# Plain fp32 in place of products of parts in the self-attention and the queries of a decoder layer, with the orders of the prologue redone

### What does this kernel compute?

```python
def _L0_attn_ref(x, Wq, Wk, Wv):                       # x (b, 256, 256), one head
    q, k, v = (jnp.einsum('btd,od->bto', x, W) for W in (Wq, Wk, Wv))
    weights = jax.nn.softmax(jnp.einsum('bqd,bkd->bqk', q, k) / 16, axis=-1)
    return jnp.einsum('bqk,bkd->bqd', weights, v)

def _L0_xattn_ref(q, k, v, mask, wq, wk, wv, wo):      # 16 heads of 16
    ...                                                # query, key_, value = projections, by head
    query, key_ = apply_rope(query, cos, sin), apply_rope(key_, cos, sin)
    scores = jnp.einsum('bhqd,bhkd->bhqk', query, key_) / 4
    attn = jax.nn.softmax(jnp.where(mask == 0, -1e9, scores), axis=-1)
    ...                                                # attn @ value, heads joined, @ wo.T

x = x + _L0_attn_ref(_layernorm(x), ...)
x = x + _L0_xattn_ref(_layernorm(x), ctx_1024, ctx_1024, mask, ...)
x = x + _L0_ffn_ref(_layernorm(x), ...)                # top 2 of 8 experts, gelu, 256 -> 128 -> 256
```

### What was edited?

The operands of the self-attention and of the queries are kept whole in fp32, and their products are single plain fp32 matmuls. The weights Wv of the self-attention and Wq of the queries aren't split any more. The keys and values of the context, wo, the routing and the experts keep their parts. Batch 0's tiles are made and copied out in halves, each half in a bank of its own, the one half by ScalarE and the other by VectorE. The factor that zeroes queries of a fully masked row goes into the reciprocal deviation of the second normalisation, in place of a product with the tables of cosines and sines. The first 12 of the 42 steps are written out in the prologue's orders on every engine; of 46 fillers 23 are left (21 at the start, and 1 and 1).

```diff
-WARM = {"warm0": 21, "warm1": 2, "warm2": 1, "warm3": 3}
-RAMP_WARM = [0, 2, 2, 2, 2, 2, 2, 2, 1, 2, 1, 1]
-BEFORE = [("warm0", 0), ("wqk", 0), ("xT", 0), ("selfY", 0), ("warm1", 0), ("selfS", 0), ("selfV", 0), ("selfPT", 0),
-          ("xT", 1), ("warm2", 0), ("selfO", 0), ("keys", 0), ("keys", 1), ("selfY", 1), ("alive", 0), ("x2T", 0),
-          ("queries", 0), ("second_queries", 0), ("maskT", 0), ("selfS", 1), ("selfV", 1), ("values", 0), ("warm3", 0),
-          ("selfPT", 1)]
-DURING = {1: [("selfO", 1)], 2: [("values", 1)], 5: [("x2T", 1)], 7: [("queries", 1)],
-          27: ...
+RAMP = 12
+BEFORE = [("warm", 21), ("wqk.0", 0), ("xT", 0), ("wqk.1", 0), ("selfY", 0), ("selfS", 0), ("selfV.0", 0),
+          ("selfV.1", 0), ("selfPT", 0), ("selfO", 0), ("keys", 0), ("xT", 1), ("keys", 1), ("x2T", 0),
+          ("queries.0", 0), ("queries.1", 0), ("selfY", 1), ("selfV", 1), ("selfS", 1), ("values", 0),
+          ("selfPT", 1), ("scores", 0), ("warm", 1), ("scores", 1), ("selfO", 1), ("scores", 2), ("maskT", 0),
+          ("values", 1), ("scores", 3), ("warm", 1), ("scores", 4), ("max", 0), ("scores", 5), ("x2T", 1),
+          ("scores", 6), ("scores", 7), ("queries", 1), ("max", 1), ("scores", 8), ("scoresT", 0),
+          ("scores", 9), ("scoresT", 1), ("scores", 10), ("scoresT", 2), ("scores", 11), ("scoresT", 3)]
+HALVES = ("xT", "selfY", "selfS", "selfPT", "selfO", "x2T")
...
+            def whole_product(ps, left, right):
+                for m in range(2):
+                    for c in range(C):
+                        last = t_.matmul(ps[:, m], left[:, c, m * P:(m + 1) * P], right[:, c, :], start=c == 0,
+                                         stop=c == C - 1)
+                return last
...
-                    last = product(ps, wqk, xT[b], 1, lambda: copied(pe, "xT", b), lambda: copied(pe, "wqk", 0))
+                    copied(pe, "xT", 1)
+                    last = whole_product(ps, wqk, xT[1])
...
-                    last = product(ps, weight(WQ), x2T[b], 1, lambda: copied(pe, "x2T", b))
+                    copied(pe, "x2T", 1)
+                    last = whole_product(ps, weight(WQ), x2T[1])
...
+                if l == 1:
+                    dve.wait_ge(mask_made, 3)
+                    v.tensor_tensor(live_rs[:, b], rs0[:, n, 0:T], alive[:], ALU.mult)
...
-            split_out("x2T", 0)
-            turn_keys(0, 1)
-            turned_masks()
-            pair_first_queries(0)
...
-            self_maximum(1)
-            turn_keys(1, 0)
-            split_out("selfV", 1)
-            turn_keys(1, 1)
-            split_out("selfPT", 1)
-            during = {1: [lambda: add_self_attention(1)], 2: [lambda: moments(1, 1)], 3: [lambda: normalise(1, 1)],
-                      5: [lambda: split_out("x2T", 1)], 7: [lambda: pair_queries(1)], 18: [centroid_squares],
+            turn_keys(0, 1)
+            copy_half("x2T", 1)
+            zero_late(1)
+            pair_first_queries(0)
+            mix_first_queries(0)
+            turn_first_queries(0)
+            turn_keys(1, 0)
...
+            turn_keys(1, 1)
+            split_first_queries(1)
+            self_maximum(1)
+            head_max(0)
+            head_max(1)
+            add_self_attention(1)
+            head_max(2)
+            moments(1, 1)
+            head_max(3)
+            normalise(1, 1)
+            head_max(4)
...
+            head_max(7)
+            pair_queries(1)
+            head_max(8)
...
-            for step in range(STEPS):
+            for step in range(RAMP, STEPS):
```

More of the change, by code:

```diff
@@ new lines @@
+BEFORE = [("warm", 21),
+          ("wqk.0", 0),
+          ("xT", 0),
+          ("wqk.1", 0),
+          ("selfY", 0),
+          ("selfS", 0),
+          ("selfV.0", 0),
+          ("selfV.1", 0),
+          ("selfPT", 0),
+          ("selfO", 0),
+          ("keys", 0),
+          ("xT", 1),
+          ("keys", 1),
+          ("x2T", 0),
+          ("queries.0", 0),
+          ("queries.1", 0),
+          ("selfY", 1),
+          ("selfV", 1),
+          ("selfS", 1),
+          ("values", 0),
+          ("selfPT", 1),
+          ("scores", 0),
+          ("warm", 1),
+          ("scores", 1),
+          ("selfO", 1),
+          ("scores", 2),
+          ("maskT", 0),
+          ("values", 1),
+          ("scores", 3),
+          ("warm", 1),
+          ("scores", 4),
+          ("max", 0),
+          ("scores", 5),
+          ("x2T", 1),
+          ("scores", 6),
+          ("scores", 7),
+          ("queries", 1),
+          ("max", 1),
+          ("scores", 8),
+          ("scoresT", 0),
+          ("scores", 9),
+          ("scoresT", 1),
+          ("scores", 10),
+          ("scoresT", 2),
+          ("scores", 11),
+          ("scoresT", 3)]
@@ new lines @@
+BEFORE_BANK = {("wqk.0", 0): 4,
+               ("xT.0", 0): 2,
+               ("xT.1", 0): 3,
+               ("wqk.1", 0): 1,
+               ("selfY.0", 0): 4,
+               ("selfY.1", 0): 2,
+               ("selfS.0", 0): 1,
+               ("selfS.1", 0): 4,
+               ("selfV.0", 0): 3,
+               ("selfPT.0", 0): 5,
+               ("selfPT.1", 0): 2,
+               ("selfV.1", 0): 6,
+               ("xT", 1): 0,
+               ("selfO.0", 0): 0,
+               ("selfO.1", 0): 5,
+               ("keys", 0): 1,
+               ("selfY", 1): 2,
+               ("x2T.0", 0): 6,
+               ("x2T.1", 0): 3,
+               ("queries.0", 0): 6,
+               ("queries.1", 0): 5,
+               ("keys", 1): 4,
+               ("maskT", 0): 2,
+               ("selfS", 1): 0,
+               ("selfV", 1): 3,
+               ("values", 0): 3,
+               ("selfPT", 1): 5,
+               ("selfO", 1): 5,
+               ("values", 1): 5,
+               ("max", 0): 3,
+               ("x2T", 1): 6,
+               ("queries", 1): 6,
+               ("max", 1): 2}
@@ L107, in put @@
         turn[item] = uses[k]
-    for item in BEFORE:
-        if item[0] not in WARM:
+    for name, b in BEFORE:
+        if name in ("warm", "scores", "scoresT"):
+            continue
+        for item in [(f"{name}.{j}", b) for j in range(2)] if b == 0 and name in HALVES else [(name, b)]:
             put(item, BEFORE_BANK[item])
     before = list(uses)
-    n = 1
-    for step in range(STEPS):
+    n = 7
+    for step in range(RAMP, STEPS):
         if step in MAX_STEP:
@@ L135 @@
 BANK, TURN, USES_BEFORE = place_work()
-SPLIT = ("xT", "selfY", "selfV", "selfPT", "x2T", "attT", "x3T")
-FIRST_QUERIES = ("queries", "second_queries")
+SPLIT = ("attT", "x3T")
+FIRST_QUERIES = ("queries.0", "queries.1")
 WV_SELF, WQ, WK, WV, WO = range(5)
@@ L183, in decoder_layer @@
         sin_k = sb("sin_k", [P, S])
-        cos_q = sb("cos_q", [P, S])
-        sin_q = sb("sin_q", [P, S])
         onehot = sb("onehot", [GROWS, E, P], F32R)
-        wqk = parts("wqk", [P, C, D])
-        wT = parts("wT", [P, 5, C, D])
+        wqk = sb("wqk", [P, C, D])
+        whole = [sb(f"weight{i}", [P, C, D]) for i in range(2)]
+        wT = parts("wT", [P, 3, C, D])
         w1s = parts("w1s", [P, C, E, DE])
@@ L221, in decoder_layer @@
         cosn = sb("cosn", [P, NB, 4, T])
-        first = [parts(f"first{b}", [P, C, S]) for b in range(NB)]
-        second = [parts(f"second{b}", [P, C, S]) for b in range(NB)]
-        third = [parts(f"third{b}", [P, C, S]) for b in range(NB)]
+        first = [sb(f"first{b}", [P, C, S]) for b in range(NB)]
+        second = [sb(f"second{b}", [P, C, S]) for b in range(NB)]
+        selfV = [sb(f"third{b}", [P, C, S]) for b in range(NB)]
+        attT = [parts(f"attT{b}", [P, C, S]) for b in range(NB)]
+        x3T = [parts(f"x3T{b}", [P, C, S]) for b in range(NB)]
         xT = x2T = first
-        selfY = selfPT = attT = second
-        selfV = x3T = third
-        parts_of = {"xT": xT, "selfY": selfY, "selfV": selfV, "selfPT": selfPT, "x2T": x2T, "attT": attT, "x3T": x3T}
+        selfY = selfPT = second
+        sides = {"xT": xT, "selfY": selfY, "selfV": selfV, "selfPT": selfPT, "x2T": x2T}
+        parts_of = {"attT": attT, "x3T": x3T}
         self_bias = sb("self_bias", [P, NB, T])
@@ L264, in decoder_layer @@
         raw_mask = probs[:, 2].bitcast(I32)
-        raw_weight = [probs[:, 3 + i] for i in range(5)]
+        raw_weight = {i: probs[:, 3 + i] for i in (WK, WV, WO)}
         raw_ctx = vals[0][:].rearrange("p t h w -> p (t h w)").rearrange("p (c n) -> p c n", c=C)
@@ L312, in decoder_layer @@
         cosn_ready = sem("cosn_ready")
-        self_bias_ready = sem("self_bias_ready")
+        self_bias_ready = [sem(f"self_bias{b}_ready") for b in range(NB)]
         self_rec_ready = sem("self_rec_ready")
@@ L463, in send_maxima @@
                              mrow[:, g % 2].bitcast(F32)).then_inc(mrow_loaded[g % 2], 16)
[L465 to L469, removed]
+            stack_keys(0, 0)
+            stack_queries(0, 0)
+            stack_queries(0, 1)
+            stack_keys(0, 1)
+            stack_keys(1, 0)
```

(183 more changed lines are left out.)

234 lines of the change are left out of this document (97 added, 137 removed).

### Where does the old version spend its time?

The page is one execution under the profiler, slowest core; times in us unless marked ns, Lnnn a source line. Parts: engine busy times, 40 slices in busy tenths (PEclk is TensorE's granted clock), DMA queues, the critical chain, the costliest instruction groups (busy, mean ns, idle before and its releaser), DMA issues.

```text
span 120.3 us, 2591 instructions; the slowest of 8 cores (119.1 to 120.5 us)
## 1 busy us (share of the span) xinstructions
PE 109.7 (91%) x866; PEld 89.5 (74%) x866; DVE 87.7 (73%) x372; ACT 67.5 (56%) x136; POOL 57.3 (48%) x82
## 2 busy tenths in 40 slices
PE   7967989978699969999989999999999999999991
PEld 2435778867588748687677686965979999999990
DVE  5675837999797998996696897677245799457941
ACT  4006797161454875575784756477557884167810
POOL 8636999647299360677039660048600387000000
PEclk9999999999999999999999999999999999999999
DMA  2899997002698970040541301300000000001102
GB/s 42 216 231 285 318 195 185 22 3 72 150 156 146 160 104 7 4 133 2 181 131 38 139 5 33 143 1 3 5 0 0 0 5 0 0 0 52 40 0 87
DMA packets 8012, 9.91 MB, mean 82 GB/s; under 512 B 1152, under 2 KB 6496, under 8 KB 8000
## 3 DMA queue, kind: packets, MB, share of 16 engines
q1 hardware_dynamic: 7584, 9.36, 32.5%
q10 hardware_dynamic: 416, 0.39, 1.4%
HBM read 6.02 MB, written 0.52 MB: 54 GB/s over the span
## 4 chain that ended last, share of the span: by engine, by line
PE 41%; DVE 23%; issue 12%; ACT 2%; DVEq 0%; ACTq 0%
DVE scores_ps L1058 8%; PE scores_ps L1438 5%; DVE maxima L1058 4%; PE scores_ps L1252 4%; PE scoresT_ps L1252 4%; PE pv_ps L1489 3%; PE work_ps L1438 3%; PE work_ps L1268 3%; PE scoresT_ps L1438 2%; PE work_ps L1252 2%; PE scoresT_ps L1473 2%; PE scoresT_ps L1476 2%; PE pv_ps L1309 1%; PE work_ps L1243 1%; PE scoresT_ps L1268 1%
## 5 line engine op out<-in xcount | busy, mean ns | idle before, releaser
L1058 DVE CUSTOM_DVE_ANT_0 scores_ps<-scores_ps,maskN 128x256 f32<-128x256 f32 x64 | 25.4, 450 | 4.9 <-issue 4.5
L757 ACT ACTIVATE probs<-scoresT_ps 128x512 f32<-128x512 f32 x32 | 18.7, 598 | 10.8 <-PE scoresT_ps L1476 9.7
L1473 PE MATMUL scoresT_ps<-qstack,kstack 79*128 79x256 f32 (+1 forms) x64 | 17.8, 343 | 0.3 <-ACT probs L757 0.3
L1476 PE MATMUL scoresT_ps<-maskT,ident_b 128*128 128x256 bf16 x64 | 16.8, 284 | 0.0
L1454 PE MATMUL scores_ps<-kstack,qstack 79*128 79x256 f32 (+1 forms) x64 | 15.3, 323 | 0.0
L1309 PE MATMUL pv_ps<-const-bfloat16-1.0 128*128 128x512 bf16 x46 | 14.1, 422 | 0.8 <-PEq L1581 0.8
L1473 PEld LDWEIGHTS scoresT_ps<-qstack,kstack 79*128 79x128 f32 (+1 forms) x64 | 12.6, 196 | 1.0 <-issue 0.4
L1454 PEld LDWEIGHTS scores_ps<-kstack,qstack 79*128 79x128 f32 (+1 forms) x64 | 9.8, 191 | 2.7 <-issue 2.1
L501 POOL TENSOR_TENSOR rs<-var,power_c 128x2 f32<-128x2 f32 x6 | 4.2, 700 | 13.7 <-DVE var L925 13.7
L1058 DVE DVE_READ_ACCUMULATOR2_ANT maxima<- 128x1 f32 x64 | 9.0, 140 | 0.0
L1489 PE MATMUL pv_ps<-probs,vals 128*32 128x256 f32 x128 | 8.6, 385 | 0.0
(11 more groups left out here) (302 smaller groups left out, 317.7 us busy)
## 6 DMA issues: line engine op xcount, KB each, us to landing
raw_experts<-in_w SPq DMA_DIRECT2D x4, 512.0 KB, 3.7
kstack<-rope SPq DMA_DIRECT2D x12, 128.0 KB, 4.3
probs<-in_weights SPq DMA_DIRECT2D x5, 256.0 KB, 7.8
qstack<-rope SPq DMA_DIRECT2D x6, 128.0 KB, 3.1
qstack<-probs SPq DMA_DIRECT2D x5, 128.0 KB, 3.5
xr<-in_x SPq DMA_DIRECT2D x2, 256.0 KB, 6.6
vals<-in_ctxT SPq DMA_DIRECT2D x2, 256.0 KB, 8.8
out_dram<-xr SPq DMA_DIRECT2D x4, 128.0 KB, 1.7
```

The costliest lines, as they stand in the source:

```text
L757: a.activation(probs[:, i % NPROBS], scoresT_ps[i % 2][:], ACT.Exp, scale=INV_SQRT_DK).then_inc(probs_ready, 1)
L1058: last = v.tensor_tensor_reduce(ps, ps, maskN[:, t], 1.0, LOWEST, ALU.add, ALU.max, maxima[:, b, t, h:h + 1])
L1473: t_.matmul(scoresT_ps[i % 2][:, t], kstack[0:STACK_END[b], h, t * P:(t + 1) * P], qstack[0:STACK_END[b], b, h, :], start=True, stop=False)
L1476: last = t_.matmul(scoresT_ps[i % 2][:, t], ident_b[:], maskT[:, t], start=False, stop=True)
```

### What were the times without the change?

| | |
|---|---|
| time, median of 3 runs | 122.74 us (122.51 to 122.83) |
| the profiled execution's own time | 122.61 us |
| its span (first to last instruction, slowest core) | 120.5 us |
| granted TensorE clock | 1.000 (0.998 on one core) |
| TensorE matmul / weight load busy | 109.7 us (91%) / 89.5 us (74%) |
| VectorE busy | 87.7 us (73%) |
| ScalarE busy | 67.5 us (56%) |
| GpSimd busy | 57.3 us (48%) |
| bf16 fillers (L1309) | 46, 14.1 us |

### What was expected?

Batch 1's chain, fed by VectorE, bounds the prologue, and TensorE the time from about 50 us. Terms +0.25, -0.6, +0.3, +0.3, -0.9 and -0.3 sum to -0.95 us: 121.8 us, between 119.6 and 124.1.

### Did it help?

Change in run time: +2.1%.

The changed kernel is slower: the ratio of its time to that of the kernel before is 1.0207, with a 95% interval of 1.0163 to 1.0251; the kernel before took 122.78 us in the median, so that is about 125.3 us (122.78 x 1.0207). The median of all six executions, 129.33 us, holds three in which a pair of cores ran at a mean granted clock of 0.85; the ratio leaves them out.

What follows compares the result with a forecast made beforehand.

Steps and rivals of the forecast that it cites:

- A granted clock that falls: TensorE's clock with most fillers gone: called a smaller chance, since the new products keep TensorE about as busy; no size given.
- Batch 0's queries 1.8 us earlier: Prologue, batch 0: without the split's low parts and the wait for rounding, its queries come about 1.8 us earlier.
- The maximum of batch 1 later by 0.25 us: Batch 1's self-attention maximum waits behind three plain products and two key rotations: 33.7 us in place of 33.45.
- Minus 0.6 us for the fillers before the transpose: Batch 1's chain in the prologue: fillers that ran before the transpose are gone, saving 0.6 us.
- plus 0.3 us for the output product: Batch 1's self-attention output product on TensorE: plain fp32 makes it 0.3 us longer.
- Plus 0.3 us for the query product: Batch 1's query product on TensorE: plain fp32 makes it 0.3 us longer.
- less VectorE's low part: The low part of x2T, which stood in VectorE's row of maxima, is no longer computed: -0.3 us.
- Minus 0.9 us for four fillers beside heads 8 to 11: TensorE no longer runs four fillers beside heads 8 to 11, at about 0.22 us apart: -0.9 us.
- TensorE sets the time from about 50 us: After the prologue TensorE sets the time, so whatever the prologue gains or loses should arrive at the end.
- The strongest way to the other side, 124.0 us: Batch 0's gain wasted, batch 1's chain +0.3 us per four products, maximum 0.6 us later, fillers' time idle; slower overall: 0.29.
- The sum without the clock and the waits: The forecast's terms along batch 1's chain and heads 8 to 11, summed to -0.95 us.
- The price of plain fp32 itself: TensorE's ten products as plain fp32: each grows by about 0.3 us.

### Why was the prediction wrong?

The forecast was 121.8 us, with 119.6 to 124.1 as the range and faster as the likely side; the kernel took about 125.3 us. The main cause of the slowdown, 2.5 us, is twofold. About 1.3 us is TensorE's clock, which falls to half for over 3 us in the chain of batch 1: with seven fillers back in the gap before it the clock stayed at 1.000 in the profiled execution and the kernel took 1.0102 of the time before (1.0035 to 1.0170), in place of 1.0207. The stretch of the chain that holds the fall got shorter by the same 1.3 us, from 5.88 to 4.56 us. The rest comes from the new orders: with three instructions moved as well (the rounding of Wk on ScalarE, the root of batch 1's first normalisation on GpSimd, a memset of 1.76 us on VectorE), it took 0.9995, all else as changed. This kernel, with the seven fillers and the three moves, is called the repaired one below.

- **"A granted clock that falls, with most fillers gone, is a smaller chance; the new products keep TensorE about as busy as the fillers did."** This is the step that failed most. The new work kept TensorE about as busy in sum (110.5 us, against 109.7 before), but doesn't lie where the fillers lay. After the scores of head 5 TensorE waits 1.35 us for the normalised rows of batch 1, after another wait of 0.59 us; it was busy 0.62 us from 44 to 46 us, and the clock fell at 46.5. Then the transposes of these rows took 1.09 us where the kernel before has 0.75, and the query product 2.75 us where the same product takes 1.97 at full clock. The Trainium skill, TensorE: Matmul & The Clock Gate, section "What's actually happening", says that a monitor sets the clock by how busy the engine has been lately, to one of two levels; the trace agrees, with a granted clock of 1.00 before and after the fall and 0.50 in it.
- **Batch 0's queries 1.8 us earlier.** They came later: in the median of the cores their first rotation began 19.65 us behind the first normalised row, against 19.40 before. What was missed is that the split's end frees nothing if the orders put new waits on the same chain: ScalarE sat 3.02 us before a rounding that waits for the DMA of Wk, with wqk's second half behind it; VectorE sat 2.06 us for a root that GpSimd took late; and a 1.76 us memset was put before the first rotation. In the repaired kernel the rotation began at 18.46 us, so 0.94 us of the 1.8 were there to be had. The prediction read the orders of TensorE and VectorE closely and took GpSimd's and ScalarE's for granted.
- **The maximum of batch 1 later by 0.25 us.** By the medians of the cores it was 0.96 us. In the repaired kernel it was 0.24 us, and there TensorE's three plain products released it, as forecast: the term was right for a kernel without the waits above.
- **Minus 0.6 us for the fillers before the transpose, plus 0.3 us for the output product.** From the maximum to the addition of the self-attention the chain took 5.35 us in place of 5.79: -0.44 us, against -0.3 forecast. With plain products alone put into the kernel before it stayed at 5.81 us, so the output product by itself cost nothing there.
- **A term that was missing.** From that addition to the reciprocal deviation it took 4.77 us in place of 4.18. The zeroing factor is now one more VectorE instruction between the root and the deviation, on two columns; it took 0.67 us there, and ended with the GpSimd instruction beside it (see the last section). The forecast's sum had no price for it. It is there on all cores in every run of the changed orders (4.75 to 4.77 us) and absent when plain products alone were put into the kernel before (4.18 us).
- **Plus 0.3 us for the query product, less VectorE's low part.** At full clock the stretch from the deviation to the rotation took 4.56 us in place of 4.74, so the two cancel about as forecast; with plain products alone it took 5.05, the +0.3 by itself. The clock made it 5.88 us.
- **Minus 0.9 us for four fillers beside heads 8 to 11.** Mis-sized: 3.03 us in place of 3.39, so 0.36 us. VectorE needs about 0.76 us for a head's maxima, and four heads are 3.03 us; the fillers' time could be won only down to that. The prediction gave 0.77 us for a head itself, but used it only for its other side and not in the sum.
- **"TensorE sets the time from about 50 us, so what the prologue loses arrives at the end."** Right: from head 8 to the end every run of the changed orders took 70.6 to 70.8 us in the median of its cores, against 71.0 before (the 0.36 us above is the difference), whatever it had lost ahead of it.
- **The strongest way to the other side, 124.0 us.** It named the chain of batch 1, which is where the loss lies, but by the length of four products and a maximum 0.6 us later; the clock, at 1.3 us the largest single part, wasn't in it. That 124.0 lies nearer the 125.3 measured is in part luck.
- **The sum without the clock and the waits.** The repaired kernel shows what was wrong beside them: +0.24, -0.44, +0.59, -0.18 and -0.36 make -0.15 us, and it took 0.9995 of the time before, where -0.95 us was forecast. The missing term (0.59) and the fillers (0.36 in place of 0.9) are the largest of what separates the two.
- **The price of plain fp32 itself.** Put alone into the kernel before, with all of the roundings and low parts kept, it cost 1.2 us (1.0097). In the repaired kernel it cost nothing in sum. That what is saved on VectorE and in the fillers pays for it is inferred from the two runs and not shown by a run of its own.

### What carries over to other kernels?

When fillers are taken out because real work is put in their place, look at where each gap lies and not at the sum: here gaps of 0.59 and 1.35 us ahead of a product on the chain cost 1.3 us, and four fillers taken out beside heads 8 to 11 gave back 0.36. When an engine's order is rewritten, read the orders of all of its partners for what each instruction waits on; one that waits for a DMA, or a small step that a partner takes late, moves its wait onto the chain. And before crediting time that was freed on one engine, ask which engine releases the chain next: here TensorE's three products ended within 0.3 us of VectorE's row, and moves that look like 0.8 us are worth 0.3.

### What did the runs show of the hardware?

- A VectorE multiplication of two columns (128x2) took 0.23 or 0.67 us. In the timeline of the changed kernel each ends within 0.02 us of the GpSimd instruction beside it (at 25.16 and 45.02 us, against 24.85 + 0.29 = 25.14 and 44.28 + 0.73 = 45.01):

```profile
24.85 0.29 POOL L685 CAST ident_b<-ident 128x128 bf16<-128x128 f32 x1
24.93 0.23 DVE L1029 TENSOR_TENSOR live_rs<-rs,alive 128x2 f32<-128x2 f32 x1
...
44.28 0.73 POOL L604 TENSOR_TENSOR rope<-rope 128x256 fp32r<-128x256 f32 x1
44.35 0.67 DVE L1029 TENSOR_TENSOR live_rs<-rs,alive 128x2 f32<-128x2 f32 x1
```

  The second took 0.67 or 0.68 us on all eight cores of every run of the changed orders, beside the same GpSimd instruction. No run takes that instruction away. The Trainium skill, SBUF — State Buffer, section "Who interferes with whom", says that a VectorE instruction with two SBUF inputs contends with a GpSimd instruction that reads SBUF, and that whichever comes second waits until the first is done. The trace agrees: both of its inputs are in SBUF, and the rotations beside it that read one input from PSUM took their usual 0.41 us with GpSimd at work.
- Plain fp32 on 128x256 took 0.43 us from one matmul to the next (1.73 us from the start of one product of four to the next, 28.46 to 30.19 in the repaired kernel), and the three-part product of twelve about 1.4 us (1.44 in the chain of waits of the kernel before): the plain form costs 0.3 us more for each product, and 1.2 us for the kernel when nothing else is changed.
- On the slowest core of the changed kernel the clock fell although no wait of TensorE between 40 us and the fall was longer than 1.35 us; all eight cores of the profiled execution passed the same place at full clock once 7 fillers, at 0.22 us each, lay in it. The fall isn't certain either way: with the three moves and no fillers one core of eight kept its clock, and with the fillers one core in one of four executions lost it (0.986). In the kernel before, too, one execution of 13 had a core at 0.986, and took 125.12 us.
